# Row product behind the other pair's squares, side work behind the second pair, one signal per product, and the first-layer weights loaded in parts

**Profiler page.** The page is one execution under the profiler, slowest core; times in us unless marked ns, Lnnn a source line. Parts: engine busy times, 40 slices in busy tenths (PEclk is TensorE's granted clock), DMA queues, the critical chain, the costliest instruction groups (busy, mean ns, idle before and its releaser), DMA issues.

```text
span 548.0 us, 21335 instructions
## 1 busy us (share of the span) xinstructions
PE 479.5 (87%) x8649; PEld 379.5 (69%) x8649; DVE 337.3 (62%) x1012; ACT 270.8 (49%) x983; POOL 255.8 (47%) x538
## 2 busy tenths in 40 slices
PE   7989999997997799888988786888878999999991
PEld 7877777766665566655666564565656899999991
DVE  4347777776789867787687853778467233333320
ACT  1135555552767656665565652666120355555550
POOL 5222322252478736674566623567006146565532
PEclk9979999999999999999999997999657799999997
DMA  8271000000100000000000084000011033323321
GB/s 263 77 302 51 2 0 1 1 1 0 63 4 4 5 4 4 19 4 18 4 18 4 14 277 79 7 15 4 17 31 26 11 45 45 46 43 45 46 30 22
DMA packets 12604, 22.62 MB, mean 41 GB/s; under 512 B 2176, under 2 KB 9504, under 8 KB 12384
## 3 DMA queue, kind: packets, MB, share of 16 engines
q1 hardware_dynamic: 7472, 16.38, 9.4%
q0 software_dynamic: 4608, 4.72, 6.2%
q10 hardware_dynamic: 432, 0.21, 0.2%
HBM read 17.25 MB, written 4.06 MB: 39 GB/s over the span
## 4 chain that ended last, share of the span: by engine, by line
PE 66%; DVE 17%; DMA 6%; issue 6%; ACT 2%; SPq 0%; POOLq 0%; DVEq 0%; ACTq 0%
PE sx L1506 8%; PE sx L1488 8%; PE sx L1400 5%; PE sx L1671 5%; DMA out<-area,idx_add 5%; PE sx L1496 4%; PE sx L1384 4%; DVE spare L1017 3%; PE duo L1686 3%; PE bank L1466 3%; PE sx L1675 3%; PE bank L1686 3%; PE duo L1319 3%; PE sx L1391 2%; DVE area L993 2%
## 5 line engine op out<-in xcount | busy, mean ns | idle before, releaser
L1488 PEld LDWEIGHTS sx<-area 64*64 64x64 f32 x4608 | 103.9, 134 | 27.6 <-issue 9.7
L1488 PE MATMUL sx<-area 64*64 64x65 f32 x4608 | 114.7, 223 | 5.0 <-issue 4.9
L1506 PE MATMUL sx<-spare,outer_l 64*64 64x390 f32 x768 | 86.2, 492 | 0.0
L602 POOL DMA_INDIRECT out<-area,idx_add x24 | 39.9, 1663 | 54.4 <-DMA out<-area,idx_add 37.7
L538 POOL COPY edge_s<-dot 128x1 f32<-128x1 f32 x144 | 26.7, 186 | 56.4 <-DVE dot L1022 25.5
L552 POOL TENSOR_TENSOR area<-area,eye_stay 128x390 f32<-128x390 f32 x48 | 45.9, 967 | 2.0
L1466 PE MATMUL bank<-ident,col 64*64 64x64 f32 x384 | 30.8, 235 | 18.2 <-DVE col L989 14.2
L1007 DVE SCALAR_TENSOR_TENSOR area<-area,sx 128x780 f32<-128x780 f32 x48 | 45.9, 957 | 0.3
L538 POOL COPY dot_turn<-dot 128x1 f32<-128x1 f32 x144 | 26.8, 186 | 36.0 <-DVE dot L1027 23.4
L786 ACT ACTIVATE area<-sx,area 128x128 f32<-128x128 f32 x144 | 39.8, 375 | 2.4 <-PE sx L1675 1.8
L1671 PE MATMUL sx<-area 128*128 128x128 f32 x288 | 38.9, 288 | 1.6 <-issue 0.8
(11 more groups left out here) (306 smaller groups left out, 1089.3 us busy)
## 6 DMA issues: line engine op xcount, KB each, us to landing
w2a<-w SPq DMA_DIRECT2D x1, 4608.0 KB, 14.0
area<-xp SPq DMA_DIRECT2D x8, 384.0 KB, 8.7
big<-w SPq DMA_DIRECT2D x1, 3072.0 KB, 13.0
big<-w SPq DMA_DIRECT2D x2, 768.0 KB, 16.6
front<-b SPq DMA_DIRECT2D x1, 768.0 KB, 4.6
x_rows<-front SPq DMA_DIRECT2D x16, 48.0 KB, 2.0
out<-hid SPq DMA_DIRECT2D x16, 48.0 KB, 2.0
tokw<-tok_w SPq DMA_DIRECT2D x1, 576.0 KB, 5.6
```

The costliest lines, as they stand in the source:

```text
L602: pool.indirect_dma_start(out=out, out_offset=bass.IndirectOffsetOnAxis(ap=idx_add[:, j:j + 1], axis=0), in_=yout[j % 2], in_offset=None, ...
L1488: pe.matmul(P[k][halves[t], u, h, :], src[halves[u], t, h, 0:NPATCH], src[halves[u], t, h, :], start=(h == 0), stop=False)
L1506: pe.matmul(P[k][halves[t], u].rearrange("p h n -> p (h n)"), outer_l[k][halves[u], t, :], outer_r[k][halves[u]].rearrange("p h n -> p (h ...
```

**Old kernel.**

| | us |
|---|---|
| median of 3 runs | 546.45 |
| profiled execution | 549.8 |
| its span | 548.0 |
| TensorE matmul busy | 479.5 (87%) |
| VectorE busy | 337.3 (62%) |
| ScalarE busy | 270.8 (49%) |
| GpSimd busy | 255.8 (47%) |

**Computes.**

```python
def moore_penrose_iter_pinv(x, iters=6):
    ...
    z = jnp.swapaxes(x, -1, -2) / (jnp.max(col) * jnp.max(row) + 1e-15)
    I = jnp.eye(x.shape[-1], dtype=x.dtype)
    for _ in range(iters):
        xz = x @ z
        z = 0.25 * z @ (13.0 * I - xz @ (15.0 * I - xz @ (7.0 * I - xz)))
    return z

# attention: B = 16 images, 12 heads, 65 x 65 matrices
pinv = moore_penrose_iter_pinv(expB, pinv_iters)
prod = expA @ (pinv @ (expC @ v_aug))
ctx = prod[..., :-1] / jnp.maximum(prod[..., -1:], 1e-08)
h = h + (ctx.transpose(0, 2, 1, 3).reshape(B, N, C) @ proj_w + proj_b)

# feed-forward: E = 8 experts, D = 192, H = 768, top 2
h1 = jax.nn.relu(flat_x @ W1e + b1e)
acc = acc + (h1 @ W2e + b2e) * ge[:, None]
```

**Patch.** Five edits. The row product moves from the middle of the other pair's square (after 3 of 6 heads) to its end, ahead of the drop product. TensorE's side work (`between`) moves from behind the first pair's outer product to behind the second's. VectorE's side work (`beside`) moves from behind the second pair's border to between its step and its border. The outer product and the row product each signal once, with their last matmul, where every matmul or every half did. The upper 128 rows of the first-layer weights are loaded right after those of the second layer (once the embedding is done), and the other 64 rows in 16 parts, two for each expert, one expert for each step of the last group's first 8.

```diff
@@ sync engine (DMA issue)
             sp.dma_start(w2a[:, :, :], w2).then_inc(w2_in, 16)
+            sp.dma_start(w1h, w1[:, 0:DH_, :].rearrange("e p n -> p e n")).then_inc(w1_in, 16)
...
+            def rest_of_w1(e):
+                for k in range(2):
+                    sp.wait_ge(x_ok[k], STEPS * (GROUPS - 1) + 1 + e)
+                for u in range(2):
+                    sp.dma_start(w1l[DL_ * u:DL_ * (u + 1), e, :],
+                                 w1[e, DH_:D, HID // 2 * u:HID // 2 * (u + 1)]).then_inc(w1_in, 16)
+
-            for t in range(PAIRS - 1):
+            for t in range(PAIRS - 4):
                 token_rows(t)
-                if t == PAIRS - 5:
-                    for k in range(2):
-                        sp.wait_ge(x_ok[k], STEPS * (GROUPS - 1) + 1)
-                    sp.dma_start(w1h, w1[:, 0:DH_, :].rearrange("e p n -> p e n")).then_inc(w1_in, 16)
-                    for u in range(2):
-                        sp.dma_start(w1l[DL_ * u:DL_ * (u + 1)],
-                                     w1[:, DH_:D, HID // 2 * u:HID // 2 * (u + 1)].rearrange("e p n -> p e n"),
-                                     ).then_inc(w1_in, 16)
-                    sp.dma_start(b1_rows[:, :], b1.rearrange("e (m p) -> (e m) p", p=128)).then_inc(w1_in, 16)
+            for e in range(3):
+                rest_of_w1(e)
+            sp.dma_start(b1_rows[:, :], b1.rearrange("e (m p) -> (e m) p", p=128)).then_inc(w1_in, 16)
+            token_rows(PAIRS - 4)
+            for e in range(3, E):
+                rest_of_w1(e)
+            for t in range(PAIRS - 3, PAIRS - 1):
+                token_rows(t)
@@ scalar and vector engines: waits follow the new counts
-                act.wait_ge(edge_done, 2 * (r + 1))
+                act.wait_ge(edge_done, r + 1)
...
-                dve.wait_ge(prod_done[k], 4 * (STEPS * g + n + 1))
+                dve.wait_ge(prod_done[k], STEPS * g + n + 1)
@@ vector engine
+            def beside(g, n):
+                if n in (1, 7):
+                    context(2 * g - 2 + n // 7)
+                if n in (3, 9):
+                    t = 2 * g - 2 + n // 9
+                    residual(t, 0, 128)
+                    residual_written(t)
+                    statistics(t, 0, 128)
+                    statistics_written(t)
+                    variance(t, 0, 128)
+                if n in (4, 10):
+                    layer_norm(2 * g - 2 + n // 10, 0, 128)
+                if n == 6:
+                    logits(2 * g - 2, 0, 128)
+                if n == 0 and g > 1:
+                    logits(2 * g - 3, 0, 128)
...
             for g in range(GROUPS):
                 for n in range(STEPS):
                     for k in range(2):
+                        if n == STEPS - 1 and g < GROUPS - 1:
+                            begin(g + 1, k)
+                        step(g, n, k)
+                        if g and k == 1:
+                            beside(g, n)
                         if n < STEPS - 1:
-                            step(g, n, k)
                             border(g, n + 1, k)
-                        else:
-                            if g < GROUPS - 1:
-                                begin(g + 1, k)
-                            step(g, n, k)
-                            if g < GROUPS - 1:
-                                border(g + 1, 0, k)
-                    if g and n in (1, 7):
-                        context(2 * g - 2 + n // 7)
-                    ...
+                        elif g < GROUPS - 1:
+                            border(g + 1, 0, k)
@@ tensor engine
                 for u in range(2):
-                    pe.matmul(edges[k][halves[u]], columns[k][halves[u]].rearrange("p t c -> p (t c)"),
-                              ident[halves[u], halves[u]], start=True, stop=True).then_inc(edge_done, 1)
+                    last = pe.matmul(edges[k][halves[u]], columns[k][halves[u]].rearrange("p t c -> p (t c)"),
+                                     ident[halves[u], halves[u]], start=True, stop=True)
+                last.then_inc(edge_done, 1)
...
-            def square(g, n, k, midway):
+            def square(g, n, k, then):
...
-                    if h == HM - 1:
-                        midway()
+                then()
                 if n < 4:
...
-                        pe.matmul(P[k][halves[t], u].rearrange("p h n -> p (h n)"), outer_l[k][halves[u], t, :],
-                                  outer_r[k][halves[u]].rearrange("p h n -> p (h n)"), start=False,
-                                  stop=True).then_inc(prod_done[k], 1)
+                        last = pe.matmul(P[k][halves[t], u].rearrange("p h n -> p (h n)"), outer_l[k][halves[u], t, :],
+                                         outer_r[k][halves[u]].rearrange("p h n -> p (h n)"), start=False, stop=True)
+                last.then_inc(prod_done[k], 1)
...
                         square(g, n, k, lambda: edge_of_other(g, n, k))
                         outer(g, n, k)
-                        if g and k == 0:
+                        if g and k == 1:
                             between(g, n)
```

More of the change, by code:

```diff
@@ L974, in begin @@
                 if g:
-                    dve.wait_ge(prod_done[k], 4 * (STEPS * g - 1))
+                    dve.wait_ge(prod_done[k], STEPS * g - 1)
                     dve.wait_ge(yh_ok[k], 10 * g)
-                    dve.wait_ge(edge_done, 2 * (edge_number(g - 1, STEPS - 1, k) + 1))
+                    dve.wait_ge(edge_done, edge_number(g - 1, STEPS - 1, k) + 1)
                 dve.tensor_scalar(col[k][:, :, 0:HH], gall[:, j, :, NPATCH].rearrange("p (t h) -> p t h", t=2),
@@ L1266, in fetch_w1 @@
                 dve.tensor_copy(b1s[p], b1t[:, bass.ds(e, 1), :].rearrange("p a m -> p (a m)")).then_inc(w1s_ok, 1)
-            dve.wait_ge(w1_in, 64)
+            dve.wait_ge(w1_in, 16 * (2 * E + 2))
             dve.wait_ge(b1T_done, 1)
@@ L1689, in second_layer @@
                 last.then_inc(l2_done, 1)
-            pe.wait_ge(w1_in, 64)
+            pe.wait_ge(w1_in, 16 * (2 * E + 2))
             pe.transpose(sx[0][:, 0, 0:E * MT], b1_rows[:, :], ident[0:E * MT, 0:E * MT]).then_inc(b1T_done, 1)
```

**Estimate beforehand.** In the inverse stage TensorE was taken to set the pace, fed by VectorE and ScalarE chains that only just close in time. Gains of 8 + 6 + 5 - 4 = 15 us gave 532 us, 521 to 543 in 8 cases of 10.

**After the run.** Faster: a run takes 2.7% less time than it did.

| | before | after |
|---|---|---|
| median | 547.92 us (4 runs, 542.42 to 550.17) | 530.74 us (4 runs, 528.05 to 532.4) |
| ratio | | 0.9727, 95% interval 0.9672 to 0.9782 |
| profiled execution, span | 548.0 us | 527.4 us |
| TensorE matmul busy | 479.5 us (87%) | 476.0 us (90%) |
| VectorE busy | 337.3 us (62%) | 354.1 us (67%) |

A forecast was written before the change was run, and what follows sets the result against it.

The forecast's parts named there:

- The weights in parts: Inverse stage, bulk first-layer weight load: removes TensorE's 4.9 us stop and 3.4 us of slow clock after it, together 8 us.
- The row product behind the squares: Inverse stage: a late VectorE column has some 0.3 us more before TensorE stops, over 21 waits about 6 us.
- The side work behind the second pair: Inverse stage: gives back about half of TensorE's 5.5 + 4.8 us waits for context and tokens, 5 us.
- Signals: Inverse stage, signals per product: worth nothing that shows.
- Collisions and the early load: 4 us taken off the gain for new collisions on VectorE and for the early weight load.
- The way to no gain: ScalarE's chain sets the beat, 14 us over 96 half-steps; 4.9 us stop moves to attention; 549 us; no separate chance given.

**Why the prediction was right, and where its terms were not.**

532 us was forecast, 15 us less than before, and 530.74 measured, inside the range; the ratio of 0.9727 is 15 us too. That the single terms add up to this is in part luck: the row product's gain was not there by itself, and came from its meeting with the side work. The inverse stage treats four groups of images one after the other, and all but the first have side work (the end of the group before) slipped in. Term by term:

- **The weights in parts, 8 us forecast.** With this part alone the kernel took 539.53 us against 545.99 (ratio 0.989), 6.0 us, and the last group of the stage fell from 65.92 to 58.47 us, 7.5 us. The step held in its mechanism. What it removes: TensorE stood for 4.9 us with no wait that the trace shows, behind a load of 4.5 MB of weights, and then ran at a lower granted clock. The reading that its instructions arrived late is borne out by the DMA queues: in each of the six kernels with the bulk load, 8.7 to 9.2 us pass between two instruction blocks that otherwise come every 3 to 7 us, and TensorE starts again 2.7 to 2.9 us after the late one. The slow clock was put too high, at 3.4 us, as 0.17 of a stretch of 20 us: it was at half speed from 333.0 to 339.8 us, and for the first 2.2 of these TensorE stood still anyway, so that 4.6 us at half speed, or 2.3 us, are left. The early part was not tried apart from the 16 small ones.
- **The row product behind the squares, 6 us forecast.** Here the step failed as it was put, as a gain of its own. Alone it made the kernel slower, 549.96 us for 545.99 (ratio 1.0076); most of this goes with a lower granted clock, and at the same clock (0.941 to 0.949) it is 550.3 us for 549.2, still no gain. That a late column would have some 0.3 us more at each of 21 waits came near the mark: TensorE's waits for a column fell by 5.0 us. But it held only for them. VectorE's side work stands behind a border that waits for the row product, so it came later too, and TensorE's waits for the context and the tokens (2.1 us), for the router's logits (1.4) and for ScalarE's edge (2.1) ate all of it. Only the one group without side work got shorter (51.88 us for 53.72), and half of that is TensorE's busy time, for a reason that stays open.
- **The side work behind the second pair, 5 us forecast.** Alone it gave 0.4%, 543.93 us for 545.99, with 1 inside the interval; at the same clock it is some 4 us (544.6 for 549.2). The waits of 5.5 and 4.8 us vanished whole, not by half. VectorE did come to wait for the apply products (4.3 us), but what cost time was a wait that the forecast left out: TensorE's waits at the row product for a column rose from 17.4 to 24.2 us. And VectorE's order is not shown to matter: with the row product moved and VectorE's side work left in its place, the third group takes the same 60.31 us as with both moved, and the kernel 541.29 us for 540.07, which the scatter covers.
- **The two together.** Forecast as 6 + 5, less the 4 us taken off for collisions, so 7 us. With both, the kernel took 540.07 us for 549.21, ratio 0.9879, which on 547.92 is 6.6 us. The sum was right by luck, since the forecast had two separate gains: the ratios of the two alone multiply to 1.0036, so 1.6% or some 8.6 us come from their meeting. At the same clock (0.941 to 0.949) the two took 538.7 us for 549.2, where the late row product alone gains nothing and the side work alone some 4 us, which leaves about 6 us for the meeting. TensorE's waits for other engines in the stage agree: 30.3 us before, 31.3 and 27.3 with one of the two, 22.0 with both, where adding would give 28.3. With the side work half a step later TensorE no longer waits for what VectorE makes behind the late row product, and the late row product takes up the late columns that the moved side work brings.
- **Signals, nothing forecast.** Alone 542.49 us for 545.99 (ratio 0.9958, 1 within the interval). VectorE's column read follows the start of the outer product by 0.97 us and not 1.04, and the first and third groups get 0.5 to 0.6 us shorter. The term was put at nothing and is, by the ratio, 2.3 us, with nothing and 5 us both in reach of the interval.
- **Collisions and the early load, 4 us taken off.** The early load of 3 MB cost nothing that shows: TensorE is busy for all of the 10 us in which the DMA engines are busy for 0.97 or more. VectorE's busy time did rise by 16.8 us, most of it in one small instruction that meets GpSimd's additions, but two kernels of which one has this and the other hasn't take the same 60.31 us for the third group.

The main cause of the 2.7% is thus in two parts of about equal size: the bulk load of the expert weights no longer holds up TensorE's instructions in the last group (ratio 0.989), and the late row product together with TensorE's side work behind the second pair take 2.8 of 63.1 us from the third group, which has side work, and 1.2 of 53.7 from the first, which has none (ratio 0.9879). With the signals (0.9958) they multiply to 0.9729; the whole change measured 0.9727; with intervals of half a percent and more on each, so close a match is chance. The way to no gain that the prediction named, ScalarE's chain as the beat, does show, but as 1.7 us over ten waits of at most 0.2 us. The stop of 4.9 us did not come back in the attention stage.

**What to carry to other kernels.**

Two moves of which one alone gains nothing and the other little can be worth making together. Before work is put off to relieve one wait, ask what else stands behind it and who waits for that: here the late row product paid only once TensorE asked half a step later for what VectorE makes behind it. Compare executions at the same granted clock before a difference of 1% is called a gain or a loss. Load weights for a later stage in small parts, or under a stage that keeps running beside them, and look in the trace for stops with no releaser while a bulk load lands, and for instruction blocks missing from the DMA queues just before them. When parts of a change are timed alone, time the pair as well before dropping the one that loses.

**What the runs showed of the hardware that was not expected.**

- VectorE's small dot product over the row (`dot_out`), 0.22 us as a rule, takes 0.95 us where it runs beside a long GpSimd addition. In the kernel after, VectorE and GpSimd:

```profile
159.89 0.95 DVE L1030 CUSTOM_DVE_ANT_0 dot_out<-edge_s 128x65 f32<-128x65 f32 x1
...
162.00 0.21 DVE L1030 CUSTOM_DVE_ANT_0 dot_out<-edge_s 128x65 f32<-128x65 f32 x1
...
162.09 0.93 POOL L560 TENSOR_TENSOR area<-area,eye_stay 128x390 f32<-128x390 f32 x1
```

  The long one begins while a GpSimd addition runs that began at 159.70 us and took 1.05; the short one begins 0.09 us before the next addition. This is so for all: of the 96 in the kernel after, exactly the 26 that begin while such an addition runs take 0.95 us, and 9 during which one begins don't; in the kernel before the counts are 8 and 10. The 18 more of 0.95 us are most of VectorE's added busy time (13.2 of 16.8 us). Yet they aren't what the time hangs on: with the row product and the side work of both engines moved there are 24 of 0.95 us, with VectorE's side work left in its old place there are 8, and the third groups are equally long, 60.31 us. The Trainium skill, "SBUF — State Buffer", section "SBUF: two separate sides", says that VectorE and GpSimd share a pair of ports as an exclusive lock when the VectorE instruction has two SBUF inputs and GpSimd's reads SBUF, and that the one that starts first keeps the pair for its whole length; this instruction has two such inputs (the same tile twice), GpSimd's addition reads two SBUF tiles, and the trace agrees, with all 26 that start second at 0.95 us.
- A bulk load can hold up an engine's instructions. In the inverse stage a block of 16 KB comes on queue 8 every 3 to 7 us; behind the bulk load of 4.5 MB 8.7 to 9.2 us passed between two, and TensorE stood for 3.5 to 5.5 us. The early load of 3 MB, which keeps the DMA engines busy for 0.97 of the stretch from 40 to 50 us, at 391 GB/s in the kernel with the weights in parts alone, doesn't touch the attention stage (TensorE busy 10.00 of 10.00 us). There the blocks come 12 to 36 us apart even in the kernel before. That would be reason enough, but the packets differ too: the late block of the inverse stage falls into the second part of the bulk load, which moves some 200 GB/s in packets most of which are under 2 KB. Which of the two it is was not tried.
- With four signals instead of one on a product, the engine that waits for it starts 0.07 us later (1.04 us after the product's start, for 0.97).
